# A four-layer graph transformer in one launch: ScalarE spreads the inverse sums, and four loads and makings change their place

## The chip, the cores and the metric

One core of a Trainium2 chip (trn2) runs the whole kernel in one launch. The metric is the time of one execution on the device in microseconds; lower is better. PE is TensorE, DVE is VectorE, ACT is ScalarE, POOL is GpSimd, SP is SyncE, which here issues most of the DMAs.

## The reference

Eight batches of 1024 rows by 256 go through four layers, with an adjacency matrix of 1024 x 1024 per batch:

```python
# L0: norm, 8 heads of 32, the adjacency as mask and as edge term; then a gelu MLP
nx = ln(x, g1, b1); q, k, v = heads(nx @ wq + bq), heads(nx @ wk + bk), heads(nx @ wv + bv)
attn = softmax(q @ k.T / sqrt(32) + where(adj > 0, 0.1 * adj * adj, -inf))
x1 = x + (attn @ v) @ wo + bo
x  = x1 + gelu(ln(x1, g2, b2) @ w1 + b1) @ w2 + b2
# L1, L2: one head of 256, masked, no bias on q, k, v
x  = ln(x + softmax(mask(x @ Wq @ (x @ Wk).T / 16)) @ (x @ Wv) @ Wo + bo)
# L3: 8 heads of 32 with biases, masked
x  = ln(x + concat(softmax(mask(q @ k.T / sqrt(32))) @ v) @ Wo + bo)
```

All matrices are fp32; the kernel keeps that precision by products of high and low parts.

## The kernel before

The stages run one after the other: L0's attention (`multi_head_layer` with `pre_norm`), the MLP (`mlp_layer`), L1 and L2 (`single_head_layers`), L3 (`multi_head_layer` again). Each stage is a block with one hand-written program per engine; semaphores are all that ties the engines, and each engine runs its instructions in the order written.

**Multi-head layers.** The unit of work is an item: one tile of 128 queries with one head. A batch has 64 items, and four items (one group of heads of one tile) are a pass `p`; items 4p to 4p+3 belong to pass p, and a batch is 16 passes. An item goes through five steps. PE multiplies its scores (`score`, L551). DVE adds the penalty and takes the row minimum (`least`, L745). ACT takes the exponential and its row sum into `row_sum` (`exponential`, L928). PE transposes the result in two halves of four blocks (`turn`, L572) into the two PSUM banks `turned`; half 2i goes to bank 0, half 2i+1 to bank 1. ACT or DVE copies each half into SBUF (`copy_half`, L721): of the eight halves of a pass, numbered from `half` = 8p, DVE takes half+1 and half+3, ACT the others. PE may write a bank only after the half before in it was copied. Once a pass, PE multiplies the four transposed items of the pass before with the values (`weigh`, L591), and ACT copies the result `summed` into `heads` (`keep_heads`, L941).

The division by the row sums comes at the end, for all eight heads of a tile at once. Two passes ahead of the tile's output (`output_tile(p + 2)`), DVE takes the reciprocal of the eight sums (`invert`, L803) and spreads them, each 32 times, to the 256 columns of `inverse` (L808). In the next pass PE transposes `inverse` (`factor`, L652), DVE multiplies `heads` by it (L820), ACT and DVE split the product in a high and a low part (L949, L826), and PE multiplies it with Wo (`output`). A tile's output comes in every second pass, in the last batch in every pass; a layer has 64.

The order of a pass is written by hand, in the loops `for p in passes`. In short (the numbers are halves and items of pass p):

```
PE   turn +0 +1, weigh, side, turn +2 +3, score 4, factor, turn +4 +5, score 5, output, score 6, turn +6 +7, side, score 7
DVE  copy +1, least 3, low_heads, copy +3, invert (L803, L808), least 4, scale_heads, least 5, add_output, least 6
ACT  keep_heads, copy -6, exp -1, copies -4 -3, exp 0, high_heads, copies -2 -1, round, exp 1, copy +0, exp 2, round
```

So the copy of half+2 and the exponential of item 3 stand in ACT's next pass, right behind `keep_heads`. Beside this runs the side work: for the coming batch the inputs are transposed (`turn` work, L642), rounded (L969) and turned into q, k and values. In L0, x is normed first: DVE takes the moments (L115, L117), POOL the inverse deviation (`deviate`, L122 and L124), DVE scales (L129). POOL also makes the penalties out of the adjacency (`make_penalty`): five operations a tile in L0 (L491 to L502), one in L3 (L505); `penalty_tile` says in which pass. At the start of L0, SP loads eight tiles of x, then the identity that every transposition reads (L457), then eight tiles of adjacency; ACT loads and rounds the weights.

**MLP.** SP's loop over the rounds h (L1055) loads the next x and stores the last result. In round 6 (`BATCH - 2`) it also loads the matrices and spreads of L1 and L2 (L1068, L1069), and the first input of L1 into `part_high` (L1073). The last round multiplies these matrices.

**L1 and L2.** A step is one tile of one batch; there are 128, and four steps of tail. At `load_step` (L1370) SP loads L3's weights. In the four `make_steps` ACT and DVE round one matrix each into a high and a low part (L1637, L1640, L1720), and in the first of them PE also multiplies the spread bias of the values (`spread_v`, made by DVE at that step's end), behind the step's other work and ahead of the next step's scores.

Of the kernel before, what the change touches and what calls it, by code (L numbers as in the profile page):

```python
# [33 lines left out]
P = 128  # L34
# [73 lines left out]
def spread(dram):  # L108

    return dram.rearrange("(a n) -> a n", a=1).partition_broadcast(P)  # L110
# [127 lines left out]
def penalty_tile(unit):  # L238

    if unit < HALF:  # L240
        if unit == FIRST_UNIT + 2:
            return 0
        return unit + HALF if 0 < unit + HALF < TILES else None
    g, t = divmod(unit - TILES - 1, UNITS)
    return TILES * (g + 1) + t if t < TILES and g + 1 < BATCH else None
# [18 lines left out]
def multi_head_layer(nc, tag, shared, weights, x_dram, adj_dram, out_dram, pre_norm, packed=None, coming=None):  # L264
# [5 lines left out]
    with ExitStack() as ctx:  # L270
# [130 lines left out]
        with nc.Block() as block:  # L401

            @block.sync
            def _(sp):
# [49 lines left out]
                if pre_norm:  # L454
                    for n in range(INPUT_RING):
                        load_x(n)
                    sp.dma_start(ident[:], packed["ident"]).then_inc(s_const, 16)  # L457
                for t in range(TILES):
# [22 lines left out]
            def _(pool):  # L481
                def make_penalty(n):
# [3 lines left out]
                    if pre_norm:  # L486

                        if n:

                            pool.wait_ge(s_penalty, n)  # L490
                        nc.gpsimd.tensor_scalar(edge[:], adj, 0.1 ** 0.5, 0.0, ALU.mult, ALU.add).then_inc(s_value, 1)  # L491
                        pool.wait_ge(s_value, n + 1)
# [241 lines left out]
            def _(dve):  # L734
# [62 lines left out]
                def invert(n):  # L797
                    if n is None:
                        return
                    g, t = divmod(n, TILES)  # L800
                    sums = row_sum[:, g % 2, t, :]
                    dve.wait_ge(s_probs, ITEMS * g + GROUP_ITEMS + GROUP * (t + 1))
                    nc.vector.reciprocal(sums, sums).then_inc(s_reciprocal, 1)  # L803
                    dve.wait_ge(s_reciprocal, n + 1)
                    if n:

                        dve.wait_ge(s_side, index["factor", n - 1] + 1)
                    nc.vector.tensor_copy(  # L808
                        inverse[:].rearrange("p g (h d) -> p g h d", d=HEAD_DIM),
                        sums.rearrange("p (g h) -> p g h", h=GROUP).unsqueeze(3)  # L810
                        .to_broadcast([P, GROUPS, GROUP, HEAD_DIM])).then_inc(s_inverse, 1)

# [105 lines left out]
            def _(act):  # L918
# [13 lines left out]
                def keep_heads(unit):  # L932
# [8 lines left out]
                    nc.scalar.copy(heads[:, n % HEADS_RING, group, :], summed[:]).then_inc(s_heads, 1)  # L941

                def high_heads(n):
                    if n is None:
# [45 lines left out]
                for p in passes:  # L990
# [13 lines left out]
                    exponential(item + 2)  # L1004
                    round_side(second_work(p))
                    if first_work(p) == first_queries:
                        move(act, first_queries)
# [4 lines left out]
def mlp_layer(nc, tag, shared, x_dram, out_dram, single, single_packs):  # L1012
# [6 lines left out]
    with ExitStack() as ctx:  # L1019
# [32 lines left out]
        with nc.Block() as block:  # L1052

            @block.sync
            def _(sp):  # L1055
                for h in range(BATCH):
# [3 lines left out]
                    if h:  # L1060
                        sp.dma_start(x_sb[h % 2][:], view(x_dram, h)).then_inc(s_x[h % 2], 16)
                        for i in range(TILES):
                            sp.wait_ge(s_sum, (h - 1) * TILES + i + 1)
                            sp.dma_start(view(out_dram, h - 1)[:, i, :], x_sb[(h - 1) % 2][:, i, :]
                                         ).then_inc(s_out, 16)
                    if h == BATCH - 2:
                        for layer, w in enumerate(single_packs):
                            sp.dma_start(single_raw[layer][:], matrices(w["matrices"])).then_inc(s_single, 16)  # L1068
                            sp.dma_start(single.spreads[layer][:].rearrange("p v n -> p (v n)"),  # L1069
                                         spread(w["spreads"])).then_inc(s_single, 16)  # L1070

                        sp.wait_ge(s_w_low, DIM_TILES)
# [225 lines left out]
def single_head_layers(nc, tag, shared, weights, drams, adj_dram, coming, coming_packed):  # L1298
# [8 lines left out]
    with ExitStack() as ctx:  # L1307
# [48 lines left out]
        def iteration(attend):  # L1356
# [12 lines left out]

            load_step = TILES * (ROUNDS - 1) + 1 if attend else None  # L1370
            make_steps = range(load_step + 2, load_step + 2 + len(coming_raw)) if attend else range(0)
            side_banks = [side] if attend else [*scores, side]
# [434 lines left out]
```

## Time and profile before

| | |
|---|---|
| median of 3 runs | 3994.74 us (3994.68 to 3995.46) |
| the profiled execution's own time | 3994.6 us |
| its span, first to last instruction | 3992.5 us |
| mean granted clock of TensorE | 0.988 |
| busy: PE, DVE, ACT, POOL | 3864.2, 3062.9, 2681.3, 1823.4 us |
| L0's attention, MLP and one-head layers, L3 | to about 1258, to 2780, to the end |

Busy time counts instructions that run; an engine that waits at a semaphore is idle. The window rows give the busy time of each engine in a stretch, and the clock that was granted to TensorE there, as a share of 2.4 GHz. In a timeline row the bracket tells how long the engine sat idle before it, and which engine's instruction ended that.

### The profile page before, as it was taken

The numbers are of one execution on the slowest core, as the hardware profiler recorded it, in microseconds if no ns is written. First come the engines' busy times: TensorE is split into PE (matmuls) and PEld (weight loads), VectorE is DVE, ScalarE is ACT, GpSimd is POOL, SyncE is SP. The second block draws the span as 40 slices with busy tenths as digits, with TensorE's granted clock in tenths as the row PEclk, the third lists the DMA queues.
The fourth block names the chain that finished last, engine by engine and source line by source line (L and its number), as shares of the span: only waits on it lengthen the run. The fifth ranks groups of instructions, "written<-read, shape, count | busy, mean of one in ns | idle before, by whom it ended". The sixth has DMA issues, their size and how long they took to land. (4 is left out here: it accounts for less than half of the span.)

```text
span 3992.5 us, 99953 instructions
## 1 busy us (share of the span) xinstructions
PE 3864.2 (97%) x39008; PEld 3368.9 (84%) x39008; DVE 3062.9 (77%) x6268; ACT 2681.3 (67%) x5110; POOL 1823.4 (46%) x1365
## 2 busy tenths in 40 slices
PE   7999999999998999999999999997999999999998
PEld 5788888888886998889898989896888888888886
DVE  6788888888877776566666666665788888888888
ACT  5898998998996322233333333332999998998997
POOL 8648548548541111166666666665123123123121
PEclk9999999999998999999999999998999999999999
DMA  5324324323322112033333333333333333433320
GB/s 142 82 74 105 96 75 105 98 76 102 91 60 67 43 43 84 30 108 100 94 97 97 95 97 94 97 109 120 82 90 94 94 92 93 100 87 91 94 76 28
DMA packets 191972, 349.85 MB, mean 88 GB/s; under 512 B 29713, under 2 KB 133521, under 8 KB 191505
## 3 DMA queue, kind: packets, MB, share of 16 engines
q1 hardware_dynamic: 187856, 339.13, 30.3%
q8 instruction: 313, 5.13, 0.5%
q10 hardware_dynamic: 3648, 4.33, 0.4%
q14 instruction: 155, 1.26, 0.1%
HBM read 200.75 MB, written 41.94 MB: 61 GB/s over the span
## 5 line engine op out<-in xcount | busy, mean ns | idle before, releaser
L745 DVE CUSTOM_DVE_ANT_0 l_probs<-l_scores,l_penalty 128x1024 f32<-128x1024 f32 x1024 | 1238.5, 1218 | 59.8 <-PE l_turned L572 41.4
L928 ACT ACTIVATE l_probs<-l_probs,l_row_min 128x1024 f32<-128x1024 f32 x1024 | 1187.1, 1159 | 58.1 <-DVE l_row_min L745 41.1
L572 PE MATMUL l_turned<-shared_ident,l_probs 128*128 128x128 f32 x8192 | 1088.5, 275 | 15.1 <-DVE l_probs_t L721 7.9
L572 PEld LDWEIGHTS l_turned<-shared_ident,l_probs 128*128 128x128 f32 x8192 | 921.5, 141 | 183.1 <-issue 99.6
L721 ACT COPY l_probs_t<-l_turned 128x512 f32<-128x512 f32 x1536 | 848.7, 589 | 74.1 <-PE l_turned L572 72.3
L551 PE MATMUL l_scores<-l_k_stack,l_q_stack 96*128 96x512 f32 x2048 | 704.1, 431 | 28.8 <-DVE l_row_min L745 14.7
L1473 POOL TENSOR_SCALAR l_penalty<-shared_part_low 128x1024 f32<-128x1024 int32 x128 | 467.6, 3653 | 364.9 <-DVE l_row_min L1661 286.0
L591 PE MATMUL l_summed<-l_probs_t,l_values 128*32 128x128 f32 x16384 | 500.3, 274 | 1.5 <-ACT l_probs_t L721 1.5
L721 DVE COPY l_probs_t<-l_turned 128x512 f32<-128x512 f32 x512 | 352.2, 688 | 183.8 <-PE l_turned L572 180.4
L1612 ACT ACTIVATE l_probs<-l_probs,l_row_min 128x1024 f32<-128x1024 f32 x128 | 147.5, 1152 | 500.4 <-DVE l_row_min L1661 500.4
L122 POOL TENSOR_SCALAR l_moments<-l_moments 128x1 f32<-128x1 f32 x256 | 77.4, 302 | 885.1 <-DVE l_moments L117 884.5
L591 PEld LDWEIGHTS l_summed<-l_probs_t,l_values 128*32 128x32 f32 x16384 | 431.6, 110 | 44.5 <-issue 42.5
L551 PEld LDWEIGHTS l_scores<-l_k_stack,l_q_stack 96*128 96x128 f32 x2048 | 320.5, 191 | 94.7 <-DVE l_row_min L745 64.9
L505 POOL TENSOR_SCALAR l_penalty<-l_penalty 128x1024 f32<-128x1024 int32 x64 | 236.0, 3688 | 255.5 <-DMA l_penalty<-adj 252.6
L88 PE MATMUL l_summed<-l_v_high,l_probs_t_high 128*128 128x256 f32 x1024 | 300.2, 293 | 0.6 <-DVE l_result L1700 0.6
L89 PE MATMUL l_summed<-l_v_low,l_probs_t_high 128*128 128x256 f32 x1024 | 289.5, 283 | 0.0
L90 PE MATMUL l_summed<-l_v_high,l_probs_t_low 128*128 128x256 f32 x1024 | 289.5, 283 | 0.0
L496 POOL TENSOR_SCALAR l_penalty<-l_penalty 128x1024 f32<-128x1024 int32 x64 | 234.1, 3657 | 5.6
L527 POOL TENSOR_TENSOR l_rows<-l_rows,l_spreads 128x256 f32<-128x256 f32 x128 | 94.1, 735 | 295.0 <-DMA l_rows<-x 279.9
L1205 ACT ACTIVATE mlp_act_full<-mlp_hidden,shared_mlp_columns 128x512 f32<-128x512 f32 x128 | 88.3, 690 | 203.6 <-PE mlp_hidden L90 202.1
L1677 DVE TENSOR_TENSOR l_probs_t_low<-l_turned,l_probs_t_high 128x512 fp32r<-128x512 f32 x256 | 164.0, 682 | 65.9 <-ACT l_probs_t_high L1626 65.9
L88 PE MATMUL l_scores<-l_xt_high,l_q_high 128*128 128x512 f32 x512 | 204.1, 399 | 2.2 <-PEq L78 2.2
(219 smaller groups left out, 7924.6 us busy)
## 6 DMA issues: line engine op xcount, KB each, us to landing
l_penalty<-adj SPq DMA_DIRECT2D x128, 512.0 KB, 3.7
shared_part_low<-adj SPq DMA_DIRECT2D x128, 512.0 KB, 3.8
l_k_stack<-shared_part_high SPq DMA_DIRECT2D x256, 128.0 KB, 2.4
l_q_stack<-shared_part_high SPq DMA_DIRECT2D x240, 128.0 KB, 2.4
l_k_stack<-shared_part_low SPq DMA_DIRECT2D x128, 128.0 KB, 2.4
shared_part_high<-after SPq DMA_DIRECT2D x16, 1024.0 KB, 7.0
after<-l_result SPq DMA_DIRECT2D x128, 128.0 KB, 3.7
l_q_stack<-shared_part_low SPq DMA_DIRECT2D x120, 128.0 KB, 2.4
```

The lines of the kernel that those rows point to most:

```text
L88: nc.tensor.matmul(out, lhs_high, rhs_high, start=start, stop=False)
L89: nc.tensor.matmul(out, lhs_high, rhs_low, start=False, stop=False)
L90: return nc.tensor.matmul(out, lhs_low, rhs_high, start=False, stop=stop)
L496: nc.gpsimd.tensor_scalar(penalty[:, t, :], adj, 1.0, 1.0, ALU.min, ALU.subtract).then_inc(s_absent, 1)
L505: nc.gpsimd.tensor_scalar(penalty[:, t, :], adj, 0.0, PENALTY, ALU.is_equal, ALU.mult).then_inc(s_penalty, 1)
L551: op = nc.tensor.matmul(scores[item % 2][:, n * BANK:(n + 1) * BANK], q_stack[0:STACK, head, tile * P:(tile + 1) * P], k_stack[0:STACK, he ...
L572: op = nc.tensor.transpose(turned[half % 2][:, j * P:(j + 1) * P], probs[:, item % RING, k * P:(k + 1) * P], ident[:])
L591: op = nc.tensor.matmul(summed[j * HEAD_DIM:(j + 1) * HEAD_DIM, :], values[:, value_slot(g, rest // TILES), k, j * HEAD_DIM:(j + 1) * HEAD ...
L721: copy(probs_t[:, item % P_SLOTS, k:k + 4, :].rearrange("p k q -> p (k q)"), turned[half % 2][:]).then_inc(sem, 1)
L745: nc.vector.tensor_tensor_reduce(out=probs[:, item % RING, :], in0=scores[item % 2][:], in1=penalty[:, tile, :], scale=1.0, scalar=3.0e38, ...
L928: nc.scalar.activation(probs[:, item % RING, :], probs[:, item % RING, :], ACT.Exp, bias=row_min[:, head:head + 1], scale=-1.0, accum_out= ...
L1473: nc.gpsimd.tensor_scalar(penalty[:, item % 2, :], adj_sb[:, item % 2, :], 0.0, PENALTY, ALU.is_equal, ALU.mult).then_inc(s_penalty, 1)
```

## The change

- The spread of the inverse sums goes from DVE, right behind the reciprocal, to ACT, at the end of the same pass (`spread_inverse(output_tile(p + 2))`), with the same two waits: for the reciprocal, and for PE's transposition of the spread before.
- The identity is loaded behind the second tile of x.
- `penalty_tile` gives the first tile to pass FIRST_UNIT + 4, and in L0 POOL waits for all eight scaled tiles of the first batch before its first penalty.
- In the MLP, the one-head weights are loaded in round 2 and L1's first input in round 4.
- In the one-head layers, L3's weights are loaded one step earlier, and made in steps 125 to 128 instead of 123 to 126.

```diff
--- before.py
+++ after.py
@@ -238,7 +238,7 @@
 def penalty_tile(unit):
 
     if unit < HALF:
-        if unit == FIRST_UNIT + 2:
+        if unit == FIRST_UNIT + HALF:
             return 0
         return unit + HALF if 0 < unit + HALF < TILES else None
     g, t = divmod(unit - TILES - 1, UNITS)
@@ -454,7 +454,8 @@
                 if pre_norm:
                     for n in range(INPUT_RING):
                         load_x(n)
-                    sp.dma_start(ident[:], packed["ident"]).then_inc(s_const, 16)
+                        if n == 1:
+                            sp.dma_start(ident[:], packed["ident"]).then_inc(s_const, 16)
                 for t in range(TILES):
                     load_adj(0, t)
                 for p in passes:
@@ -488,6 +489,9 @@
                         if n:
 
                             pool.wait_ge(s_penalty, n)
+                        else:
+
+                            pool.wait_ge(s_normed, TILES)
                         nc.gpsimd.tensor_scalar(edge[:], adj, 0.1 ** 0.5, 0.0, ALU.mult, ALU.add).then_inc(s_value, 1)
                         pool.wait_ge(s_value, n + 1)
                         nc.gpsimd.tensor_tensor(edge[:], edge[:], edge[:], ALU.mult).then_inc(s_squared, 1)
@@ -801,14 +805,6 @@
                     sums = row_sum[:, g % 2, t, :]
                     dve.wait_ge(s_probs, ITEMS * g + GROUP_ITEMS + GROUP * (t + 1))
                     nc.vector.reciprocal(sums, sums).then_inc(s_reciprocal, 1)
-                    dve.wait_ge(s_reciprocal, n + 1)
-                    if n:
-
-                        dve.wait_ge(s_side, index["factor", n - 1] + 1)
-                    nc.vector.tensor_copy(
-                        inverse[:].rearrange("p g (h d) -> p g h d", d=HEAD_DIM),
-                        sums.rearrange("p (g h) -> p g h", h=GROUP).unsqueeze(3)
-                        .to_broadcast([P, GROUPS, GROUP, HEAD_DIM])).then_inc(s_inverse, 1)
 
                 def scale_heads(n):
                     if n is None:
@@ -939,6 +935,19 @@
                     if group == 0 and n >= HEADS_RING:
                         act.wait_ge(s_heads_low, n - HEADS_RING + 1)
                     nc.scalar.copy(heads[:, n % HEADS_RING, group, :], summed[:]).then_inc(s_heads, 1)
+
+                def spread_inverse(n):
+                    if n is None:
+                        return
+                    g, t = divmod(n, TILES)
+                    act.wait_ge(s_reciprocal, n + 1)
+                    if n:
+
+                        act.wait_ge(s_side, index["factor", n - 1] + 1)
+                    nc.scalar.copy(
+                        inverse[:].rearrange("p g (h d) -> p g h d", d=HEAD_DIM),
+                        row_sum[:, g % 2, t, :].rearrange("p (g h) -> p g h", h=GROUP).unsqueeze(3)
+                        .to_broadcast([P, GROUPS, GROUP, HEAD_DIM])).then_inc(s_inverse, 1)
 
                 def high_heads(n):
                     if n is None:
@@ -1003,6 +1012,7 @@
                     copy_half(act, nc.scalar.copy, half, s_copied_act)
                     exponential(item + 2)
                     round_side(second_work(p))
+                    spread_inverse(output_tile(p + 2))
                     if first_work(p) == first_queries:
                         move(act, first_queries)
 
@@ -1063,11 +1073,12 @@
                             sp.wait_ge(s_sum, (h - 1) * TILES + i + 1)
                             sp.dma_start(view(out_dram, h - 1)[:, i, :], x_sb[(h - 1) % 2][:, i, :]
                                          ).then_inc(s_out, 16)
-                    if h == BATCH - 2:
+                    if h == 2:
                         for layer, w in enumerate(single_packs):
                             sp.dma_start(single_raw[layer][:], matrices(w["matrices"])).then_inc(s_single, 16)
                             sp.dma_start(single.spreads[layer][:].rearrange("p v n -> p (v n)"),
                                          spread(w["spreads"])).then_inc(s_single, 16)
+                    if h == 4:
 
                         sp.wait_ge(s_w_low, DIM_TILES)
                         sp.dma_start(shared.place(shared.part_high, F32, DIM), view(out_dram, 0)
@@ -1367,8 +1378,8 @@
 
 
 
-            load_step = TILES * (ROUNDS - 1) + 1 if attend else None
-            make_steps = range(load_step + 2, load_step + 2 + len(coming_raw)) if attend else range(0)
+            load_step = TILES * (ROUNDS - 1) if attend else None
+            make_steps = range(load_step + 5, load_step + 5 + len(coming_raw)) if attend else range(0)
             side_banks = [side] if attend else [*scores, side]
 
             def parity(h):
```

ACT's order in L0, from the exponential of the pass's third item (4p+2) to that of its fourth. Before:

```order
L928 ACTIVATE l_probs,l_row_sum<-l_probs,l_row_min 128x1024 [waits l0_min]
L941 COPY l_heads<-l_summed 128x128 [waits l0_summed]
L721 COPY l_probs_t<-l_turned 128x512 [waits l0_summed,l0_turned]
L928 ACTIVATE l_probs,l_row_sum<-l_probs,l_row_min 128x1024 [waits l0_min]
L721 COPY l_probs_t<-l_turned 128x512 [waits l0_summed,l0_turned] x2
```

and now:

```order
L924 ACTIVATE l_probs,l_row_sum<-l_probs,l_row_min 128x1024 [waits l0_min]
L947 COPY l_inverse<-l_row_sum 128x256 [waits l0_side,l0_reciprocal]
L937 COPY l_heads<-l_summed 128x128 [waits l0_summed]
L725 COPY l_probs_t<-l_turned 128x512 [waits l0_summed,l0_turned]
L924 ACTIVATE l_probs,l_row_sum<-l_probs,l_row_min 128x1024 [waits l0_min]
```

The spread (L947) has come in ahead of the copy of `summed`, the copy of half+2 and the next exponential. DVE's order in the same pass, from its copy of half+1. Before:

```order
L721 COPY l_probs_t<-l_turned 128x512 [waits l0_summed,l0_turned]
L745 ISA l_probs,l_row_min<-l_scores,l_penalty 128x1024 [waits l0_turned,l0_scores]
L745 ISA l_row_min 128x1
L826 TENSOR_TENSOR l_heads_low<-l_heads,l_heads_high 128x256 [waits l0_heads_high]
L721 COPY l_probs_t<-l_turned 128x512 [waits l0_summed,l0_turned]
L803 RECIPROCAL l_row_sum<-l_row_sum 128x8 [waits l0_probs]
L808 COPY l_inverse<-l_row_sum 128x256 [waits l0_side,l0_reciprocal]
L745 ISA l_probs,l_row_min<-l_scores,l_penalty 128x1024 [waits l0_turned,l0_scores]
```

and now:

```order
L725 COPY l_probs_t<-l_turned 128x512 [waits l0_summed,l0_turned]
L749 ISA l_probs,l_row_min<-l_scores,l_penalty 128x1024 [waits l0_turned,l0_scores]
L749 ISA l_row_min 128x1
L822 TENSOR_TENSOR l_heads_low<-l_heads,l_heads_high 128x256 [waits l0_heads_high]
L725 COPY l_probs_t<-l_turned 128x512 [waits l0_summed,l0_turned]
L807 RECIPROCAL l_row_sum<-l_row_sum 128x8 [waits l0_probs]
L749 ISA l_probs,l_row_min<-l_scores,l_penalty 128x1024 [waits l0_turned,l0_scores]
```

The reciprocal keeps its place behind the copy of half+3; only the spread behind it is gone. POOL's order at the start of L0 has the same rows as before; the first operation of its first penalty has one wait more:

```order
L122 TENSOR_SCALAR l_moments<-l_moments 128x1 [waits l0_moments]
L124 TENSOR_TENSOR l_moments<-l_moments,shared_exponent 128x1 [waits l0_shifted]
L495 TENSOR_SCALAR l_edge<-l_penalty 128x1024 [waits l0_normed,l0_adj0]
L497 TENSOR_TENSOR l_edge<-l_edge 128x1024 [waits l0_value]
L500 TENSOR_SCALAR l_penalty<-l_penalty 128x1024 [waits l0_squared]
```

## Rows read from the trace of the kernel before

**Rows 1.** Windows by stage: PE, PEld, DVE, ACT, POOL busy (x count), clock, DMA share, GB/s.

```profile
157.00:1258.00 1101.00, 1083.45 (x13476) 923.59 (x13478) 915.36 (x1751) 991.48 (x1924) 635.48 (x432) 1.00 0.33 88
2884.00:3860.00 976.00, 972.08 (x12028) 833.92 (x12030) 854.70 (x1645) 887.82 (x1723) 281.89 (x212) 1.00 0.35 92
```

**Rows 2.** Timeline of PE in L3: start us, us, engine line op, [idle before <-releaser].

```profile
3012.42 1.09 PE L572 MATMUL l_turned<-shared_ident,l_probs 128*128 128x128 f32 x8
3013.84 1.11 PE L572 MATMUL l_turned<-shared_ident,l_probs 128*128 128x128 f32 x8
```

**Rows 3.** The same of ACT.

```profile
3012.54 0.19 ACT L928 ACTIVATION_READ_ACCUMULATOR l_probs<-l_probs,l_row_min 128x1 f32 x1
3012.94 0.27 ACT L941 COPY l_heads<-l_summed 128x128 f32<-128x128 f32 x1 [0.21 <-DVE l_heads_low L826]
3013.11 0.58 ACT L721 COPY l_probs_t<-l_turned 128x512 f32<-128x512 f32 x1
```

**Rows 4.** The same of DVE.

```profile
3014.16 0.19 DVE L803 RECIPROCAL l_row_sum<-l_row_sum 128x8 f32<-128x8 f32 x1
3014.38 0.29 DVE L808 COPY l_inverse<-l_row_sum 128x256 f32<-128x256 f32 x1
```

**Rows 5.** Timeline, first and last reciprocal and the transposes beside it (62 per layer).

```profile
157.22 1.00 PE L572 MATMUL l_turned<-shared_ident,l_probs 128*128 128x128 f32 x7
157.53 0.19 DVE L803 RECIPROCAL l_row_sum<-l_row_sum 128x8 f32<-128x8 f32 x1
...
3965.89 1.11 PE L572 MATMUL l_turned<-shared_ident,l_probs 128*128 128x128 f32 x8
3966.21 0.19 DVE L803 RECIPROCAL l_row_sum<-l_row_sum 128x8 f32<-128x8 f32 x1
```

**Rows 6.** Groups by line: operation, tiles xcount | busy us, mean ns | idle before.

```profile
L808 DVE COPY l_inverse<-l_row_sum 128x256 f32<-128x256 f32 x128 | 57.0, 445 | 8.9 <-PE l_side L652 4.6
...
L949 ACT CAST l_heads_high<-l_heads 128x256 fp32r<-128x256 f32 x128 | 52.2, 408 | 18.3 <-PE l_side L90 18.3
```

**Rows 7.** A wait of PE in L0, and L0's waits: us in total, times, longest.

```profile
180.14 0.73 PE L551 MATMUL l_scores<-l_k_stack,l_q_stack 96*128 96x512 f32 x2 [1.41 <-DVE l_row_min L745]
...
PE l_scores L551 <- DVE l_row_min L745: 12.3, 13, 1.4
```

**Rows 8.** Windows of three stretches with stops of PE (columns of group 1).

```profile
83.00:95.00 12.00, 10.09 (x111) 8.24 (x109) 8.20 (x17) 8.80 (x19) 11.41 (x10) 0.86 0.56 126
95.00:107.00 12.00, 8.55 (x108) 6.86 (x108) 9.03 (x18) 8.90 (x18) 11.41 (x10) 1.00 0.12 31
107.00:120.00 13.00, 10.43 (x104) 8.89 (x105) 10.49 (x22) 7.64 (x14) 2.85 (x7) 0.74 0.05 15
```

**Rows 9.** Timeline of the start of L0.

```profile
11.18 0.66 PE L642 MATMUL l_side<-shared_ident,shared_x_in 128*128 128x128 f32 x2 [11.18 <-DMA shared_ident<-ident]
11.87 0.37 ACT L969 CAST l_xt_high<-l_side 128x256 fp32r<-128x256 f32 x1 [1.09 <-PE l_side L642]
...
18.68 1.04 POOL L491 TENSOR_SCALAR l_edge<-l_penalty 128x1024 f32<-128x1024 int32 x1
19.92 1.98 DVE L129 TENSOR_SCALAR shared_x_in<-shared_x_in,l_moments 128x256 f32<-128x256 f32 x1
22.15 0.87 DVE L129 TENSOR_SCALAR shared_x_in<-shared_x_in,l_moments 128x256 f32<-128x256 f32 x1
...
107.47 0.41 DVE L129 TENSOR_SCALAR shared_x_in<-shared_x_in,l_moments 128x256 f32<-128x256 f32 x1 [2.97 <-POOL l_moments L124]
```

**Rows 10.** Timeline of ACT at the end of the one-head layers.

```profile
2702.48 1.15 ACT L1612 ACTIVATE l_probs<-l_probs,l_row_min 128x1024 f32<-128x1024 f32 x1 [4.34 <-DVE l_row_min L1661]
2709.01 1.15 ACT L1612 ACTIVATE l_probs<-l_probs,l_row_min 128x1024 f32<-128x1024 f32 x1 [4.32 <-DVE l_row_min L1661]
2721.45 1.15 ACT L1612 ACTIVATE l_probs<-l_probs,l_row_min 128x1024 f32<-128x1024 f32 x1 [9.72 <-DVE l_row_min L1661]
2728.59 1.15 ACT L1612 ACTIVATE l_probs<-l_probs,l_row_min 128x1024 f32<-128x1024 f32 x1 [4.42 <-DVE l_row_min L1661]
```

## The prediction

> **What bounds the kernel now.** I read the windows by stage first, then the timeline of one pass on each engine, then the rows of the two ends. In the two multi-head layers, which this change mostly touches, PE is busy 1083.45 of 1101 us and 972.08 of 976 us, at the full granted clock [rows 1]. So an engine that gets less work gives nothing back by itself there, and a wait that is put in front of PE costs its whole length.
>
> The timeline of an output pass of layer L3 shows how tightly ACT and PE are tied. PE transposes item 4p+1 (`turn(half+2)`, `turn(half+3)`) at 3012.42 and starts on item 4p+2 (`turn(half+4)`) at 3013.84 [rows 2]. The latter writes the PSUM bank that ACT empties with its copy of half+2, from 3013.11 to 3013.69 [rows 3]: PE starts 0.15 us after that copy ends. DVE empties the other bank (half+3), then inverts the eight sums, 3014.16 to 3014.35, then spreads them over 256 columns, 3014.38 to 3014.67 [rows 4], and goes on to the next minimum.
>
> **The spread on ACT.** In the order of ACT (section on the change) the spread comes behind the exponential of item 4p+2 and ahead of the copy of `summed` and of the copy of half+2. In rows 3 that place is 3012.73, the end of the accumulator read. But the spread waits for the reciprocal, which is ready at 3014.35, because DVE reaches it only after its copy of half+3, and that waits for PE's second transpose. So ACT, which runs in order, stands 1.6 us at that wait, and behind it are queued the copy of `summed`, the copy of half+2 and the next exponential. Worked out on rows 2 to 4: the reciprocal ends 3014.35; 0.05 to wake ACT; the spread 0.38 to the next start (an ACT copy of the same 128x256, SBUF to SBUF, takes 408 ns [rows 6], and neighbours overlap by some hundredths); the copy of `summed` 0.24 and the copy of half+2 0.57, likewise; PE's start 0.13 behind it: 3015.72 in place of 3013.84, **1.88 us of standing PE**. Nothing later in the pass gives it back: the reciprocal is tied to PE's transpose, not to a clock time, so DVE shifts with PE, and the two stretches of rows 1 hold 21.5 us of PE's idle time in 2077 us altogether. PE's `factor` reads the spread only in the next pass, so that use is early enough.
>
> How many: 128 spreads [rows 6], 64 a layer, each in a pass of its own. The distance from the reciprocal back to the transposes repeats through the timeline of both layers: the first pair has the reciprocal start 0.31 us behind PE's start, the last 0.32, the pair of rows 2 and 4 0.32 [rows 5]; it gives a stop of 1.86 to 1.88 us nearly always, 1.7 in the few passes where PE's `factor` lies between. The last two spreads of a layer come after its last transposes and hold nobody. 2 x 62 x 1.87 = **+231.9 us**.
>
> **What DVE gets back.** The copy of rows 4 is 0.29 us, but the mean of all is 445 ns [rows 6]: some in L0 are held while POOL works on the penalties, and then PE stands for the next minimum. One such wait of PE is the 1.41 us before 180.14; in L0 from 157 to 1250 PE's waits for a minimum sum to 12.3 us in 13 waits [rows 7]. Bounds: 0 (another operation is held instead) and -12.3. Most of the 13 are such copies; I take **-10 us**. The others, 0.29 us each, free DVE where PE is not waiting for it: nothing.
>
> **The clock.** The new stops are long enough to matter for TensorE's clock. Three stretches of L0 show stops of PE [rows 8]: 83 to 95, PE idle 1.91 of 12 us in two main gaps, mean clock 0.86, so part of it at 1.2 instead of 2.4 GHz, which loses 12 x 0.14 = 1.7 us; 95 to 107, idle 3.45 of 12, clock 1.00; 107 to 120, idle 2.57 of 13 behind a longer stop just ahead, clock 0.74, 3.4 us lost. Stops of 1.41 us and less cost nothing: 157 to 1258 stands at 1.00 [rows 1], with the waits of rows 7 in it. A single stop of 1.87 us lies between. Bounds: no fall, 0; a fall at every stop, 124 x 1.7 = 211 us. With two of three in the longer stops and none in the shorter, I take two in five: 50 x 1.7 = **+85 us**. On this the Trainium skill, page TensorE: Matmul & The Clock Gate, section HAM oscillation, speaks for less: its rule is that gaps shorter than the monitor's idle span leave the array at full rate. By that rule this term would be 0 and the sum 4215.6; the stretch from 83 to 95 with its 0.86 speaks against it here.
>
> **Start of L0.** PE's first transposes wait 11.18 us for the identity [rows 9]. It is now the third load instead of the ninth. But ACT, which rounds the transposes, has its weight work first and idles only 1.09 us before 11.87 [rows 9], so the chain of inputs starts 1.09 us earlier at most, not 4. POOL's first penalty starts at 18.68 and holds DVE: the scaling that takes 0.4 us elsewhere takes 1.98 from 19.92 [rows 9]. With the new wait for eight scaled tiles, POOL starts when DVE has scaled the last: its start at 22.15 [rows 9], less 1.09, less 1.58 for the scaling that is no longer held, less some 0.8 for a weight rounding held likewise, plus its own 0.4 = 19.1, so 0.4 us later than now, plus the semaphore. That matters: POOL makes penalties back to back through this stretch, and DVE stands for it again and again, last 2.97 us before 107.47 [rows 9]. What PE gains in front it gives back there; the exit moves with POOL. Bounds: -4 (all of the identity wait) and +1; **+0.6**. The move of `penalty_tile` from FIRST_UNIT + 2 to + 4 moves nothing in POOL's queue: no other POOL work lies between those passes.
>
> **One-head weights** are loaded four rounds earlier, part_high two rounds earlier. SP only issues these, with its waits long met, and nobody waited for them: 0. If that cover went, it could cost a load of 1024 KB, some 10 us, late once; nothing in the order asks for it.
>
> **Coming weights.** ACT's exponentials of the last items start 2702.48, 2709.01, 2721.45, 2728.59 [rows 10]. The step in which PE waits for `spread_v` lasts 12.44 us, the ones that only round weights 7.14; before, 6.53. Making starts at step 125 instead of 123, so the long step stays (PE still waits ahead of a score), one short one stays, and two fall behind the last scores: two times 0.6 and a little, **-1.5 us**, bounds -7 and +3.
>
> **Sum** against the profiled execution's own 3994.6 us (span 3992.5; the median of the runs is 3994.74, the same): 3994.6 + 231.9 - 10 + 85 + 0.6 - 1.5 = **4300.6 us, I say 4300**, 7.7% slower.
>
> **Rivals.**
> 1. *ACT stops, the clock holds.* For it: 0 of the 1.41 us stops brought a fall, and the stretch 95 to 107 had none. 3994.6 + 231.9 - 10 - 0.9 = 4216. By the rule of the Trainium skill named above it would be this one.
> 2. *ACT stops, the clock falls nearly each time.* For it: two of three stretches. 4216 + 211 = 4427.
> 3. *The stop is partly hidden,* say half, because DVE without the spread runs ahead and has the reciprocal earlier. Against it: rows 2 and 4 tie the reciprocal to PE's transposes, whatever DVE did before. 3994.6 + 116 - 11 = 4100, with some falls less.
> 4. *The other side, faster:* ACT does not hold PE at all, the spread falls into a wait that ACT has anyway. It decides if the reciprocal is done before ACT's 3012.73, 1.6 us earlier than the rows have it; then only the freed DVE counts: 3994.6 - 10 - 0.9 = 3984. The spread's length, 0.41, against ACT's idle 0.21 us there [rows 3], would even then leave 0.2 a pass.
> A change without effect would need these to cancel; the order shows that the instruction does move.
>
> **How the numbers follow.** The forecast (falls at a fifth to three fifths of the stops, its own range 4255 to 4345) 0.50; rival 1 0.22; rival 2 0.11; rival 3 0.08; rival 4 0.07; cancelling 0.02. The range reaches down over rival 1 with a spread of stop lengths, 4200, and up to half way into rival 2, 4400; left out are rivals 3 and 4 and the end of 2, near 2 in 10. 0.2% is 8 us, what a measurement of this kernel can tell from no change. Faster 0.07, same 0.02, slower 0.91.
>
> **What would show it.** In the profile after: a wait ACT `l_inverse` for DVE `l_row_sum`, 124 times and near 1.6 us, some 200 us in all; a wait of PE L576 (`turn`) for ACT's copy of about 1.9 us, once in each output pass; mean granted clock of 157 to 1258 below 1.00 (0.93 by the forecast, 1.00 by rival 1); the two layers longer by 110 to 160 us each, the MLP and one-head stages within 3 us of now; first transposes near 7 us and POOL's first penalty near 19.2. Wrong is the forecast if ACT's wait is short or if PE does not stand behind it.

## The result, and the profile after

The changed kernel took **4163.05 us** (4160.14 to 4170.34, six runs) and the kernel before 3995.1 us beside it: a ratio of 1.0421, 95% interval 1.0408 to 1.0434, 168 us slower. The prediction was 4300 us, in a range from 4200 to 4400. The direction and the mechanism came as forecast, the time lies 37 us under the range. The profiled execution took 4161.3 us, its span is 4159.3 us, 166.8 us longer than that of before.

The same output pass of L3 in the changed kernel, first TensorE's (PE's) timeline, then ScalarE's (ACT's), then VectorE's (DVE's). L576 is `turn`, L947 the spread, L937 `keep_heads`, L725 `copy_half`, L807 the reciprocal:

```profile
3140.38 1.09 PE L576 MATMUL l_turned<-shared_ident,l_probs 128*128 128x128 f32 x8
3141.23 0.72 PE L555 MATMUL l_scores<-l_k_stack,l_q_stack 96*128 96x512 f32 x2
3143.55 1.06 PE L576 MATMUL l_turned<-shared_ident,l_probs 128*128 128x128 f32 x8 [1.60 <-ACT l_probs_t L725]
```

```profile
3142.34 0.40 ACT L947 COPY l_inverse<-l_row_sum 128x256 f32<-128x256 f32 x1 [2.45 <-DVE l_row_sum L807]
3142.65 0.26 ACT L937 COPY l_heads<-l_summed 128x128 f32<-128x128 f32 x1
3142.81 0.59 ACT L725 COPY l_probs_t<-l_turned 128x512 f32<-128x512 f32 x1
```

```profile
3141.51 0.69 DVE L725 COPY l_probs_t<-l_turned 128x512 f32<-128x512 f32 x1 [0.74 <-PE l_turned L576]
3142.12 0.19 DVE L807 RECIPROCAL l_row_sum<-l_row_sum 128x8 f32<-128x8 f32 x1
```

In [rows 2] the second transposition began 1.42 us behind the first; here it begins 3.17 us behind it. PE does its score and then sits idle for 1.60 us, until ACT has emptied the bank. ACT's order is the one forecast: the wait for the reciprocal, the spread, the copy of `summed`, the copy of half+2. The reciprocal stands 1.74 us behind PE's first transposition, as in [rows 2, 4]: it is tied to PE. ACT's own wait here, 2.45 us, is one of the long ones. 95 of the 126 last 1.3 to 1.7 us, and 29 last 2.5, where ACT reached the spread sooner; in 27 of those 29 PE waits 1.6 us just the same, since PE's wait is set by when the reciprocal comes.

The waits of the whole execution (engine, line, waited for: us in total, times, longest), and the two windows of [rows 1] in the changed kernel (columns as there; L3 begins later now):

```profile
ACT l_inverse L947 <- DVE l_row_sum L807: 227.4, 126, 3.8
...
PE l_turned L576 <- ACT l_probs_t L725: 205.8, 137, 3.0
```

```profile
157.00:1258.00 1101.00, 1008.70 (x12510) 867.52 (x12509) 830.81 (x1576) 932.92 (x1843) 626.78 (x425) 0.99 0.32 83
2966.00:4140.00 1174.00, 1072.69 (x13464) 921.64 (x13463) 942.39 (x1779) 1000.78 (x1982) 287.32 (x235) 1.00 0.31 80
```

Two things in these rows part from the forecast: PE waits 1.60 us and not 1.88, and the granted clock stays at 0.99 in L0 and 1.00 in L3, where 0.93 was forecast for L0.

To see where the time lies I take marks from the timelines that every kernel has: the first and the last reciprocal of each multi-head layer, and the first and last exponential of the one-head layers. The column MLP runs from L0's last reciprocal to the first one-head exponential; the stretch from the last one-head exponential to L3's first reciprocal, 141 to 145 us, has no column. All in us, from profiled executions; "falls" are the granted clock's falls to 1.2 GHz between the first and last reciprocals.

| kernel | to the first | L0 | MLP | L1, L2 | L3 | falls L0, L3 |
|---|---|---|---|---|---|---|
| before | 157.5 | 1103.8 | 441.3 | 1040.6 | 1091.2 | 0, 0 |
| changed | 155.1 | 1190.5 | 435.0 | 1038.8 | 1181.0 | 4, 0 |
| spread back on DVE | 155.4 | 1104.2 | 436.8 | 1039.5 | 1090.5 | 0, 1 |
| spread alone | 154.8 | 1194.0 | 443.9 | 1042.0 | 1181.0 | 5, 0 |
| spread a pass later | 155.3 | 1085.7 | 437.8 | 1039.5 | 1077.8 | 0, 0 |
| the same, alone | 155.1 | 1088.6 | 444.1 | 1040.5 | 1077.9 | 0, 0 |
| reciprocal sooner | 155.8 | 1128.2 | 436.3 | 1038.9 | 1109.8 | 0, 0 |
| one more copy | 158.0 | 1239.0 | 436.3 | 1039.1 | 1231.3 | 20, 20 |
| two more copies | 157.9 | 1277.0 | 434.7 | 1039.5 | 1254.1 | 35, 24 |

The one fall of "spread back on DVE" and the last of the 24 of "two more copies" belong to the low stretch at the layer's end, which begins up to 1 us ahead of the last reciprocal there. The changed kernel loses 86.7 us in L0 and 89.8 in L3, and wins 6.3 in the MLP, 1.8 in the one-head layers and 2.4 ahead of the first reciprocal.

### The profile page after: what moved, and what is told of

The parts are those of the page before. It is cut to its first block and busy times, and to the rows that moved or that the text cites. A ratio compares the mean times of both kernels' runs of the same rounds, so it can differ in the third digit from the quotient of the medians.

```text
span 4159.3 us, 99954 instructions
## 1 busy us (share of the span) xinstructions
PE 3855.6 (93%) x39008; PEld 3371.5 (81%) x39008; DVE 3025.1 (73%) x6140; ACT 2708.8 (65%) x5238; POOL 1821.6 (44%) x1365
## 5 line engine op out<-in xcount | busy, mean ns | idle before, releaser
L576 PE MATMUL l_turned<-shared_ident,l_probs 128*128 128x128 f32 x8192 | 1084.6, 275 | 216.6 <-ACT l_probs_t L725 205.8
L576 PEld LDWEIGHTS l_turned<-shared_ident,l_probs 128*128 128x128 f32 x8192 | 925.0, 141 | 394.8 <-issue 319.0
L725 ACT COPY l_probs_t<-l_turned 128x512 f32<-128x512 f32 x1536 | 851.4, 592 | 60.2 <-PE l_turned L576 49.0
L725 DVE COPY l_probs_t<-l_turned 128x512 f32<-128x512 f32 x512 | 352.1, 688 | 176.7 <-PE l_turned L576 173.1
L509 POOL TENSOR_SCALAR l_penalty<-l_penalty 128x1024 f32<-128x1024 int32 x64 | 233.2, 3644 | 272.1 <-DMA l_penalty<-adj 269.3
L924 ACT ACTIVATION_READ_ACCUMULATOR l_probs<-l_probs,l_row_min 128x1 f32 x1024 | 207.3, 202 | 0.0
```

The lines of the kernel that those rows point to most:

```text
L509: nc.gpsimd.tensor_scalar(penalty[:, t, :], adj, 0.0, PENALTY, ALU.is_equal, ALU.mult).then_inc(s_penalty, 1)
L576: op = nc.tensor.transpose(turned[half % 2][:, j * P:(j + 1) * P], probs[:, item % RING, k * P:(k + 1) * P], ident[:])
L725: copy(probs_t[:, item % P_SLOTS, k:k + 4, :].rearrange("p k q -> p (k q)"), turned[half % 2][:]).then_inc(sem, 1)
L924: nc.scalar.activation(probs[:, item % RING, :], probs[:, item % RING, :], ACT.Exp, bias=row_min[:, head:head + 1], scale=-1.0, accum_out= ...
```

## The experiments

**Which part of the change makes the loss.** One run has everything but the move of the spread, one has that move alone.

The first edit, on the changed kernel (the definition of `spread_inverse` goes too):

```diff
                     nc.vector.reciprocal(sums, sums).then_inc(s_reciprocal, 1)
+                    dve.wait_ge(s_reciprocal, n + 1)
+                    if n:
+                        dve.wait_ge(s_side, index["factor", n - 1] + 1)
+                    nc.vector.tensor_copy(inverse...)
...
-                    spread_inverse(output_tile(p + 2))
```

The second is the same turned round, on the kernel before.

> The changed kernel with the spread of the inverse sums back on VectorE, everything else of the change kept. Theory A (ScalarE's stop at the reciprocal makes the whole loss, about 1.57 us net in each of 124 output passes): about 3985 us, some 10 under the kernel before, made of 6 us in the stage of the MLP, 2 us in the second one-head layer and 2 to 3 at the start. Theory B (the moved loads, or the wait added on GpSimd, make part of the loss): above 4000 us. VectorE's held spread copies of about 1.96 us should be back in the first layer.

> The kernel before with only the spread of the inverse sums moved to ScalarE, at the place that the change gives it. Theory A: about 4172 us, so 10 us more than the whole change, since the other parts of the change win about that much. Theory B (part of the loss comes from the other parts): clearly under 4163 us.

Measured: 3988.96 us with the spread back, 0.9983 (0.9974 to 0.9992) of before, and 4174.59 us with the spread alone, 1.0448 (1.0434 to 1.0462). So the spread makes the whole loss, 174 to 178 us, and the rest of the change is a gain: 7 us by the first run against before, 12 by the second against the changed kernel. VectorE's held copies are back too; its group in the run with the spread back, and ScalarE's in the changed kernel (count: min/median/max ns):

```profile
L812 DVE COPY l_inverse<-l_row_sum x128: 293/294/1964, 155.6 to 3970.0; 128x256 f32<-128x256 f32 x128
```

```profile
L947 ACT COPY l_inverse<-l_row_sum x128: 403/403/405, 155.3 to 4142.8; 128x256 f32<-128x256 f32 x128
```

On DVE some of these copies take 1.96 us beside POOL's penalties; on ACT none takes more than 405 ns, beside the same penalties. Two such copies on DVE in the run with the spread back, one of L0 and one of L3, with the operation of POOL (GpSimd) beside each:

```profile
325.44 2.40 POOL L506 TENSOR_TENSOR l_penalty<-l_penalty,l_edge 128x1024 f32<-128x1024 f32 x1
326.02 1.96 DVE L812 COPY l_inverse<-l_row_sum 128x256 f32<-128x256 f32 x1
...
3492.82 3.63 POOL L509 TENSOR_SCALAR l_penalty<-l_penalty 128x1024 f32<-128x1024 int32 x1 [9.20 <-DMA l_penalty<-adj]
3492.97 1.03 DVE L812 COPY l_inverse<-l_row_sum 128x256 f32<-128x256 f32 x1
```

The Trainium skill, page SBUF — State Buffer, section Who interferes with whom, says that a VectorE copy can be shut out by a GpSimd operation for that operation's whole length and that ScalarE waits for nobody. ScalarE's row agrees, and so does the first pair: the copy ends 0.14 us behind L506. The second pair differs, and there the measurement decides: all six copies of L3 that begin in the first microsecond of L509 end 1.18 or 1.19 us behind its start, and not at its end at 3.63.

**Wait or work.** The same copy, ScalarE's too, one pass later, in the pass in which DVE uses it:

```diff
                     copy_half(act, nc.scalar.copy, half - 1, s_copied_act)
+                    spread_inverse(output_tile(p + 1))
                     round_side(first_work(p))
...
-                    spread_inverse(output_tile(p + 2))
```

> The changed kernel with ScalarE's spread one pass later, in the pass in which it is used: ahead of the round work and the exponentials, behind ScalarE's copies, so that the reciprocal is long done. Theory A (the wait is the cost, not ScalarE's 0.40 us): no stop at the reciprocal, 3970 to 3985 us, as ScalarE has idle time there and VectorE is relieved of its copy. Theory C (ScalarE's added copy itself, or its later exponentials, cost): each output pass still loses 0.3 to 0.5 us, 4020 to 4045 us.

> The kernel before with only the spread moved to ScalarE, in the pass in which it is used, as in the run with the spread one pass later. If the gain over both kernels comes from VectorE's copy alone (18 us in the first layer, where GpSimd had held some of these copies for 1.96 us, and 13 us in the last): 3963 to 3970 us. Rival (the other parts of the change have a share beyond the 4.5 us of the MLP's loads): over 3972 us.

> The changed kernel with the spread in the pass in which it is used, and one more copy of it ahead, into a tile that nobody reads (work that is added and not needed). Theory A (at that place ScalarE has idle time, its copy costs nothing): 3958 to 3968 us. Rival (ScalarE's 0.31 us each is on the path there too): 3958 + 124 x 0.31 = 3996 us.

Measured: 3958.25 us, 0.9908 (0.9895 to 0.9922) of before, **faster than both kernels**. Its timeline of ACT around the spread, with no wait ahead of it:

```profile
2974.91 1.07 ACT L725 COPY l_probs_t<-l_turned 128x512 f32<-128x512 f32 x2
2975.88 0.42 ACT L947 COPY l_inverse<-l_row_sum 128x256 f32<-128x256 f32 x1
2976.18 0.39 ACT L978 CAST l_xt_high<-l_side 128x256 fp32r<-128x256 f32 x1
```

DVE's reciprocal of this spread began at 2972.01, 3.87 us ahead of it, so the spread does not wait. The time is 12 us under the range expected: that range had DVE's relief too low. The move alone, put on the kernel before, gives 3966.38 us, 0.9928 (0.9915 to 0.9940), as expected. With one more, unneeded copy it takes 3967.23 us, 9 us more than without it and not 38: L3 grows by 3.9 us, 0.06 for each added copy. A 0.31 us copy costs a fifth of itself there; at the changed kernel's place it costs all of itself (below).

These runs split the changed kernel's time. Against the later place, its L3 is 103.2 us longer, 103.2 / 62 = **1.66 us a pass**, with no fall in either; L0 is 104.8 us longer, 98 without its four falls. That is the wait's whole price, 202 us. Against the spread on DVE, the later place is 18.5 us faster in L0 and 12.7 in L3: **31 us** that DVE's relief is worth (15.2 and 13.3, so 28.5, between the two kernels without the other edits). In L3, where six of DVE's copies were held for 2.9 us in all, 9.8 us are left, 0.16 us a pass for a copy of 0.29.

How can a freed DVE gain time where PE is busy nearly throughout? The windows of L3, with the spread back on DVE and with the later place:

```profile
2879.30:3969.70 1090.40, 1079.93 (x13487) 924.38 (x13485) 952.64 (x1854) 991.46 (x1925) 295.49 (x239) 1.00 0.33 86
2861.80:3939.50 1077.70, 1070.74 (x13487) 922.23 (x13485) 946.09 (x1791) 1003.36 (x1988) 293.07 (x239) 1.00 0.34 87
```

The same 13487 matmuls at the same clock count 9.2 us less of busy time. So PE's busy time, whose ends are modelled, had short stops inside it, and most of what DVE's relief gives back in L3 was counted as busy before.

**Does the reciprocal's place set the stop?** DVE inverts before its copy of half+3, which itself waits for PE:

```diff
-                    copy_half(dve, nc.vector.tensor_copy, half + 3, s_copied_dve)
                     invert(output_tile(p + 2))
+                    copy_half(dve, nc.vector.tensor_copy, half + 3, s_copied_dve)
```

> The changed kernel with VectorE's reciprocal ahead of its copy of the half + 3 of the turned probabilities, for which it waits 0.74 us and which takes 0.6 us. Theory A (ScalarE stops until VectorE comes to the reciprocal): the reciprocal stands about 1.35 us sooner, ScalarE waits under 0.5 us, and of the 1.67 us that each output pass loses at most 0.5 stay: 3990 to 4030 us. Rival (the sums themselves, that is ScalarE's last exponential, come no sooner): no change, 4155 to 4165 us.

Measured: 4028.04 us, 1.0082 (1.0067 to 1.0097). One pass of its L3, PE, DVE and ACT in order of time:

```profile
2956.61 1.09 PE L576 MATMUL l_turned<-shared_ident,l_probs 128*128 128x128 f32 x8
...
2956.96 0.20 DVE L807 RECIPROCAL l_row_sum<-l_row_sum 128x8 f32<-128x8 f32 x1
2957.19 0.40 ACT L947 COPY l_inverse<-l_row_sum 128x256 f32<-128x256 f32 x1 [0.26 <-DVE l_row_sum L807]
...
2957.74 0.69 DVE L725 COPY l_probs_t<-l_turned 128x512 f32<-128x512 f32 x1 [0.59 <-PE l_turned L576]
...
2958.39 1.06 PE L576 MATMUL l_turned<-shared_ident,l_probs 128*128 128x128 f32 x8 [0.21 <-ACT l_probs_t L725]
```

The reciprocal now stands 0.35 us behind the transposition in place of 1.74, ACT waits 0.26 us and PE 0.21. Not every pass is as good; over the whole execution PE still waits:

```profile
PE l_turned L576 <- ACT l_probs_t L725: 73.4, 134, 1.6
```

That is 73.4 us in place of 205.8. 77 of these waits are 0.2 us, and 50 are 0.7 to 1.6; why the reciprocal is late in those passes I did not follow. 135 us of the 168 are gone by exchanging two instructions of DVE. So what held ACT was a reciprocal that had been ready to run for over a microsecond, behind a copy that had nothing to do with it.

**The clock.** The prediction gave it 85 us. To test it I lengthened PE's wait by one or two added copies of the spread into a tile `delay` that nobody reads:

```diff
+                    nc.scalar.copy(delay[:, 0, :]..., row_sum[:, g % 2, t, :]...)
                     nc.scalar.copy(inverse[:]..., row_sum[:, g % 2, t, :]...).then_inc(s_inverse, 1)
```

> The changed kernel with one more copy of the inverse sums on ScalarE ahead of its own, into a tile that nobody reads (work that is added and not needed), so that TensorE stands some 0.31 us longer in each output pass. Theory A (the standstill is paid in length alone, and TensorE's clock holds at 1.00): 124 x 0.31 = 38 us more, about 4200 us, with as few clock falls as the changed kernel, under 10 outside the two ends of the layers. The prediction's theory (a stop a little longer makes the clock fall, 1.6 us each): dozens of falls, 4230 us and more.

> The changed kernel with two such added, unneeded copies on ScalarE, a standstill some 0.62 us longer (about 2.4 us). Theory A: 124 x 0.62 = 77 us more, about 4240 us, few clock falls. The prediction's theory (falls in 4 of 10 stops or more, 1.6 us each): 50 to 124 falls in the two long layers, 4320 to 4440 us.

> The changed kernel with VectorE's reciprocal ahead of its copy of the half + 3, and two added, unneeded copies of the spread on ScalarE. Without the added copies it took 4028 us. Theory A (the clock falls with the length of TensorE's standstill, which stays under that of the changed kernel here, 0.2 + 0.6 us of 1.6): at most 10 falls in the long layers, 4028 + 77 = 4105 us or less. Rival (the added copies on ScalarE bring the falls, 163 us more as with them in the changed kernel): dozens of falls, about 4190 us.

Measured: one more 4263.4 us (ratio 1.0671, 1.0655 to 1.0687), two more 4326.03 us (1.0826, 1.0810 to 1.0842), two more with the reciprocal sooner 4097.46 us (1.0249, 1.0233 to 1.0264). With one more copy, PE's timeline of two passes of L3, and the windows of its two layers (L577 is `turn`, L556 `score` here):

```profile
3121.75 1.06 PE L577 MATMUL l_turned<-shared_ident,l_probs 128*128 128x128 f32 x8 [1.91 <-ACT l_probs_t L726]
3122.57 0.71 PE L556 MATMUL l_scores<-l_k_stack,l_q_stack 96*128 96x512 f32 x2
...
3162.33 1.83 PE L577 MATMUL l_turned<-shared_ident,l_probs 128*128 128x128 f32 x8 [1.90 <-ACT l_probs_t L726]
3163.82 1.20 PE L556 MATMUL l_scores<-l_k_stack,l_q_stack 96*128 96x512 f32 x2
```

```profile
158.00:1397.00 1239.00, 1108.62 (x13488) 952.65 (x13488) 901.06 (x1692) 1025.39 (x2053) 633.96 (x433) 0.97 0.30 79
3015.00:4245.00 1230.00, 1108.17 (x13488) 953.13 (x13488) 944.09 (x1788) 1025.38 (x2052) 291.13 (x238) 0.97 0.29 76
```

Both passes have the same wait; behind the second the eight transpositions take 1.83 us in place of 1.06 and the scores 1.20 in place of 0.71, as the clock has fallen to 1.2 GHz. Here the prediction's theory names the outcome, 40 falls and 100 us more, then 59 falls and 163 us more. Theory A, length alone, fails: it holds at 1.6 us and no longer at 1.9.

The price of a fall, from L3: one more copy adds 50.3 us there. 62 waits are 0.30 us longer (median 1.90 in place of 1.60), 18.6 us; the other 31.7 us over 20 falls are 1.6 us each. With two, 73.1 - 62 x 0.61 = 35.3 us over 23 falls (without the one at the layer's end), 1.5 each. The prediction's 1.7 was near.

Counted over the traces of six kernels (changed, spread alone, reciprocal sooner, one and two more copies, and reciprocal sooner with two more), every wait of `turn` for ACT's copy between the first and last reciprocals of the two layers that is over 0.15 us, by its length, and how many had a fall at it or within 3 us behind it:

| PE's wait, us | waits | with a fall |
|---|---|---|
| under 1.4 | 275 | 0 |
| 1.4 to 1.7 | 249 | 0 |
| 1.9 | 133 | 41 |
| 2.0 to 2.2 | 119 | 52 |
| 2.3 to 2.6 | 10 | 4 |
| 2.7 and more | 16 | 13 |

No wait was between 1.7 and 1.85 us, so where between them the falls begin stays open. The four falls of the changed kernel follow waits of 1.87, 1.87, 2.97 and 2.25 us, and none of the 106 waits of 1.6. From its timeline of PE in L0:

```profile
237.88 1.06 PE L576 MATMUL l_turned<-shared_ident,l_probs 128*128 128x128 f32 x8 [1.60 <-ACT l_probs_t L725]
258.01 1.27 PE L576 MATMUL l_turned<-shared_ident,l_probs 128*128 128x128 f32 x8 [1.87 <-ACT l_probs_t L725]
...
825.26 1.89 PE L576 MATMUL l_turned<-shared_ident,l_probs 128*128 128x128 f32 x8 [2.97 <-ACT l_probs_t L725]
868.55 1.06 PE L576 MATMUL l_turned<-shared_ident,l_probs 128*128 128x128 f32 x8 [2.25 <-ACT l_probs_t L725]
```

And it is the length of PE's wait, not the added work on ACT: with the reciprocal sooner, the same two added copies cost 69 us (124 x 0.6 = 74 was the price in length alone) with three falls in L0, each behind a wait of 1.9 us, and one at the very end of L3; at the changed kernel's place they cost 163 us.

**The MLP's loads.** The prediction held that nobody waits for them.

```diff
-                    if h == BATCH - 2:
+                    if h == 2:
...
+                    if h == 4:
```

> The kernel before with only the one-head weights loaded in round 2 and the first half of the shared weights in round 4 of the stage of the MLP. Theory A (in the kernel before, these loads delay the load of mlp_x of the sixth graph, which VectorE then waits 5.9 us for): 6 us under the kernel before, about 3989 us. Rival, as the prediction had it (nobody waits for these loads): no difference, 3995 us.

Measured: 3991.62 us, 0.9990 (0.9981 to 0.9998), 4.6 us less than before, with an interval from 0.8 to 7.6 us. The time alone barely tells this from no change; the trace shows the cause. The DMA issues of SP in the kernel before (start, us of issuing), and what VectorE waited for in the MLP:

```profile
1572.82 1.11 SPq L1068 DMA_DIRECT2D mlp_single_raw<-L_matrices  x1
...
1576.71 0.56 SPq L1073 DMA_DIRECT2D shared_part_high<-after  x1
1577.31 4.76 SPq L1061 DMA_DIRECT2D mlp_x<-attended  x1
```

```profile
DVE mlp_stats L115 <- DMA mlp_x<-attended: 5.9, 1, 5.9
```

The next x is issued behind five loads, of which three are of 1024 KB, and VectorE stands 5.9 us for it. With the loads early that wait is gone, and the only one for x is 2.2 us, in another round. Over all profiles of this study, the stage lasts 441.3 to 444.1 us in the four kernels with the loads late and 434.7 to 439.2 in the nine with them early: 6.6 us between the means (443.3 and 436.7).

**The start alone.** The kernel before with the three edits at the start of L0:

> The kernel before with only the start of the first layer changed: the identity loaded behind the second tile of x, the first penalty on GpSimd behind VectorE's normed rows, VectorE's own first penalty later. The prediction: 0.6 us more than before. The changed kernel's trace: the first reciprocal 2 to 2.5 us sooner (157.5 before), with the low-clock stretch of 6.8 us at 98 us in place of 110 us. Rival (the spread alone moves that stretch too, as its trace shows, and the start's edits are worth nothing): first reciprocal within 0.5 us of 157.5. In time at most 0.05%, so the trace decides.

Measured: 3998.3 us, 1.0004 (0.9995 to 1.0014), no difference. The first reciprocal stands at 154.8 us, 2.7 sooner, as expected of it. But it also stands at 154.8 and 155.1 in the two kernels that have the spread alone and none of these edits, and at 155.8 to 158.0 in four others that have the edits. It is early where a low-clock stretch begins at 97 to 98 us, late where it begins at 110 to 111 us, and the edits do not decide which. What they are worth by themselves stays open, within 3 us.

## Why the prediction was wrong, step by step

- **ACT stops and PE stands behind it: right.** ACT waits in 126 spreads, 227.4 us in all (124 and some 200 forecast), and without the wait (later place) nothing is lost.
- **The stop's size, 1.87 us: too long, and this is the first term that failed, by 30 us.** From the reciprocal's end to PE's start it added 0.38 + 0.24 + 0.57 and two hand-overs, 1.37 us; the rows show 1.24 (3142.31 to 3143.55): the spread gives way to the next copy after 0.31, that one after 0.16. The shift between the transpositions is 1.75, PE's idle time only 1.60, and against the later place the two layers lose 202 us in place of 232.
- **"The others free DVE where PE is not waiting for it: nothing": wrong.** The relief is 31 us, not 10; in L3, where next to none was held, it is 12.7. That PE was busy for all but 4 us of L3 in [rows 1] was no proof that DVE's time is free there, since its busy time had short stops in it.
- **The clock, +85 us: wrong, about 6.** Four falls of 1.6 us in place of 50. This term alone is 79 of the 139 us by which the sum was too high, and the one that failed most. The prediction had two lengths from rows, up to 1.41 us without a fall and longer stretches of idle time with them, and placed 1.87 between. The price of a fall was good, and the share at 1.87 us came near: 41 of 133 waits of 1.9 us brought one, two in five were taken. With three stretches behind it, that share was in part luck. But most of the real waits were 1.60, and of 524 up to 1.7 none brought a fall. So the 0.27 us of the first miss decided the second: with one added copy, when the wait is 1.90, the kernel takes 4263 us, 37 us under the forecast of 4300. The rule quoted in the prediction from the Trainium skill, page TensorE: Matmul & The Clock Gate, section HAM oscillation, gave nearly the right number here (0, where 6 was measured), but it does not hold as a bound: waits of 1.9 us, which it would let pass, bring falls in three of ten cases, and there the measurement decides.
- **MLP's loads, 0: wrong, -6.** I looked for who waits for these loads, and not for the load queued behind them on SP.
- **Coming weights, -1.5: near, about -2.** To the last one-head exponential the eight kernels with this edit take 1038.8 to 1039.5 us and the five without it 1040.5 to 1042.0. The last three steps of the changed kernel last 6.55, 12.27 and 7.13 us: the long step stays, as forecast. From the first one-head exponential to L3's first the two groups overlap (1081.3 to 1084.1 against 1083.4 to 1087.5, 2.4 us between the means), so there the gain is less sure. No run has this edit alone.
- **Start, +0.6: -2.4, not explained.** PE's first transpositions start at 6.26 us, POOL's first penalty at 19.03 (near 7 and 19.1 forecast), and DVE's scaling that waited for POOL until 107.47 in [rows 9] starts at 107.58, as forecast. The first reciprocal is 2.4 us sooner even so; that goes with where the low-clock stretch lies, see above.

Summed with the measured terms: 3994.6 + 202 - 31 + 6 - 6 - 2 - 2 = 4162, against 4161.3; the terms come from the same traces, so this shows that none is missing, and no more. The prediction's rival 1 (the clock holds, 4216) was the nearest; it had the clock right but for 6 us, and shared the misses on the stop's size, DVE's relief and the MLP.

## What to carry to other kernels

When an in-order engine gets a new wait, look at what stands ahead of the awaited instruction on the other engine: exchanging two instructions there gave back 135 of 168 us, and issuing the waiting one a pass later turned the loss into a gain of 38 us. When a term depends on a length near a point where behaviour changes, work that length out from start to start distances of the same neighbours, not from durations, since 0.3 us decided over some 60 here (40 falls). And for each moved DMA ask which load is queued behind it, not only who waits for it.

## What the runs showed of the hardware

Waits of PE of up to 1.7 us, one in every 17 to 20 us of dense work, never lowered TensorE's clock (524 waits, 249 of them of 1.4 us or more); those of 1.9 us did in 41 of 133 cases, those of 2.7 us and more in 13 of 16: from 1.9 us on it was a chance that grew with the length. Each fall cost 1.5 to 1.6 us. A ScalarE copy of 128x256, SBUF to SBUF, takes 403 ns, but its neighbour starts 0.31 us behind it. On VectorE the same copy takes 0.29 us, and up to 1.96 us beside a GpSimd operation.
